# An f16 spectral tower on eight cores: six of eight scale loads issued by ScalarE, a PSUM bank of its own for the inverse's last fill, takes and transposes reordered

**Profile.** The page is one execution under the profiler, slowest core; times in us unless marked ns, Lnnn a source line. Parts: engine busy times, 40 slices in busy tenths (PEclk is TensorE's granted clock), DMA queues, the critical chain, the costliest instruction groups (busy, mean ns, idle before and its releaser), DMA issues.

```text
span 1183.2 us, 31065 instructions; the slowest of 8 cores (1174.3 to 1183.2 us)
## 1 busy us (share of the span) xinstructions
PE 917.2 (78%) x12953; PEld 592.3 (50%) x12953; DVE 575.4 (49%) x1083; ACT 637.5 (54%) x1118; POOL 496.0 (42%) x737
## 2 busy tenths in 40 slices
PE   5347897887888788888898888888894692975837
PEld 2124565675667566766676663332121352444724
DVE  4345554654556465556654652233103467446357
ACT  2245665664666566556665668788982521532220
POOL 3984367643568543687343532233200610320010
PEclk9556688996989899989888988999986555555558
DMA  6368787668776778876667744544422000000000
GB/s 159 81 122 133 169 155 153 129 119 177 126 172 125 129 142 161 183 147 125 135 121 145 127 119 123 126 105 114 125 49 63 7 1 1 1 1 1 1 0 10
DMA packets 216320, 120.67 MB, mean 102 GB/s; under 512 B 183586, under 2 KB 184914, under 8 KB 216180
## 3 DMA queue, kind: packets, MB, share of 16 engines
q1 hardware_dynamic: 216180, 118.68, 48.7%
HBM read 61.60 MB, written 10.89 MB: 61 GB/s over the span
## 4 chain that ended last, share of the span: by engine, by line
PE 37%; DVE 17%; ACT 17%; issue 9%; POOL 7%; SPq 6%; DMA 6%; ACTq 0%; DVEq 0%; POOLq 0%
PE bank L203 15%; ACT dev L729 4%; SPq L371 4%; ACT rows L786 4%; DVE dev L880 3%; PE bank L619 2%; POOL hidden L1099 2%; DMA scale<-rstd_dram 2%; ACT squares L718 2%; PE bank L1314 2%; DVE half_inv L862 2%; PE bank L581 2%; PE bank L606 2%; PE bank L480 2%; ACT half_inv L710 1%
## 5 line engine op out<-in xcount | busy, mean ns | idle before, releaser
L1099 POOL TENSOR_TENSOR hidden<-dev,hidden 128x512 f16<-128x512 f32 x160 | 189.8, 1186 | 359.0 <-ACT hidden L733 359.0
L729 ACT ACTIVATE dev<-dev,shift,gain 128x512 f32<-128x512 f32 x160 | 130.5, 816 | 220.5 <-DVE dev L880 220.5
L872 DVE TENSOR_SCALAR dev<-bank,bias 128x512 f32<-128x512 f32 x160 | 119.6, 748 | 158.7 <-PE bank L203 158.1
L880 DVE TENSOR_TENSOR dev<-dev,scale 128x512 f32<-128x512 f32 x160 | 129.1, 808 | 125.1 <-DMA scale<-rstd_dram 124.4
L718 ACT ACTIVATE squares<-dev 128x512 f32<-128x512 f32 x160 | 99.4, 621 | 76.4 <-DVE dev L872 75.8
L203 PE MATMUL bank<-inv_y,half_inv 104*128 104x256 f16 x768 | 120.4, 299 | 23.2 <-DVE half_inv L862 23.2
L203 PE MATMUL bank<-fwd_y,rows 128*128 128x52 f16 x1536 | 108.1, 230 | 34.0 <-DVE spec_y L884 20.1
L203 PEld LDWEIGHTS bank<-inv_y,half_inv 104*128 104x128 f16 x768 | 98.7, 149 | 65.9 <-DVE half_inv L862 30.4
L203 PE MATMUL bank<-hidden,conv_w 128*128 128x512 f16 x384 | 120.3, 427 | 1.1 <-issue 1.1
L203 PEld LDWEIGHTS bank<-fwd_y,rows 128*128 128x128 f16 x1536 | 100.8, 167 | 40.8 <-DVE spec_y L884 21.8
L480 PE MATMUL bank<-squares,mean_sel 128*32 128x64 f32 x2560 | 79.3, 249 | 40.0 <-ACT squares L718 37.1
(11 more groups left out here) (264 smaller groups left out, 1545.8 us busy)
## 6 DMA issues: line engine op xcount, KB each, us to landing
scale<-rstd_dram SPq DMA_DIRECT2D x160, 256.0 KB, 3.9
mix_w<-in_mix_w SPq DMA_DIRECT2D x16, 624.0 KB, 6.2
mix_w<-hidden SPq DMA_DIRECT2D x132, 64.0 KB, 2.0
rstd_dram<-rstd SPq DMA_DIRECT2D x160, 32.0 KB
spec_dram<-stage SPq DMA_DIRECT2D x32, 156.0 KB, 3.6
mixed<-spec_dram SPq DMA_DIRECT2D x16, 312.0 KB, 3.3
variants<-hidden SPq DMA_DIRECT2D x60, 64.0 KB, 2.0
rows<-hidden SPq DMA_TRANSPOSE x128
```

What stands on the lines that cost most here:

```text
L729: act.activation(chunk, chunk, ACT.Gelu if 1 <= P < LAYERS else ACT.Identity, bias=shift[:, P:P + 1], scale=gain[:, P:P + 1]).then_inc(s[" ...
L872: dve.tensor_scalar(dev_chunk(g, t), conv_bank(g, t)[:], 1 / W_SCALE, bias[:, P:P + 1], ALU.mult, ALU.add).then_inc(s["dev_ready"], 1)
L880: dve.tensor_tensor(d, d, scale[n % SCALES][:], ALU.mult).then_inc(s["normed"], 1)
L1099: pool.tensor_tensor(state[:, QCOLS + t * CHUNK:QCOLS + (t + 1) * CHUNK], dev_chunk(g, t), state[:, t * CHUNK:(t + 1) * CHUNK], ALU.subtra ...
```

**Starting point.**

| | us |
|---|---|
| median of 3 runs | 1188.33 |
| lowest, highest | 1184.24, 1188.44 |
| profiled execution, its own time | 1185.07 |
| its span, slowest core (core 2) | 1183.2 |
| spans of the eight cores | 1174.3 to 1183.2 |
| PE, ACT, DVE, POOL busy in the span | 917.2, 637.5, 575.4, 496.0 |

**Reference program.**

```python
def spectral_conv(x, w1, w2):                 # 12 x 12 low modes kept
    x_ft = jnp.fft.rfft2(x)
    ...                                       # einsum('bixy,ioxy->boxy') on the two corners
    return jnp.fft.irfft2(out_ft, s=(h, w))

h = layer_norm(x @ fc0_w + fc0_b, ln0_g, ln0_b)           # [images, 64, 64, 32]
for i in range(4):
    x1 = spectral_conv(h, w1, w2)
    x2 = jnp.einsum('bchw,oc->bohw', h, conv_w[i]) + conv_b[i]
    h = layer_norm(x1 + x2, ln_g[i], ln_b[i])             # over the 32 channels
    if i < 3:
        h = gelu(h)
h = gelu(h @ fc1_w + fc1_b)                               # 32 -> 128
h = gelu(h @ fc2_w + fc2_b)                               # 128 -> 64
h = h @ fc3_w + fc3_b                                     # 64 -> 1
...                                                       # then a two-layer token transformer
```

**Modification.**

`var_ps` of both halves now shares bank 6, and bank 7 is given to fill 3 of `inverse_w`. Fills 2 and 3 are multiplied together at (6, late). The takes of fill 3 come before the gelu and the normalize of t = 7. The takes of the forward transform are reordered at t = 2 and 3. ScalarE issues six of the eight scale loads of a slot, between its gelu and its f16 copy; SyncE keeps those that begin a half, behind the store of that half, which comes one chunk later. The last transpose of a slot moves to t = 0 of the next, and the high half of each transpose waits only for the high part of `hidden`. GpSimd's weight centering is spread otherwise over the chunks.

```diff
-    var_ps = [bank[6][:, 0:VARS], bank[7][:, 0:VARS]]
+    var_ps = bank[6][:, 0:VARS]
+    half_ps = (bank[2], bank[3], bank[2], bank[7])
...
-    TURN_AT = {4: 0, 5: 1, 6: 2, 7: 3}
+    TURN_AT = {4: 0, 5: 1, 6: 2}
+    TAKE_Y_AT = {2: (0, 1), 3: (2, 3)}
-    INVERSE_AT = {(5, 1): (0,), (6, 0): (1,), (6, 1): (2,), (7, 0): (3,)}
+    INVERSE_AT = {(5, 1): (0,), (6, 0): (1,), (6, 1): (2, 3)}
+    TAKE_INVERSE_AT, LAST_TAKE_AT = {5: (0,), 6: (1, 2)}, {6: (0, 1, 2, 3)}
+    TAKE_INVERSE_FIRST_AT = {7: (3,)}
-    STORE_AT = {1: 0, HALF_NCH + 1: 1}
+    STORE_AT = {2: 0, HALF_NCH + 2: 1}
+    CENTER_AT = ((), (0, 1, 2), (3, 4, 5), (6,))
...
+    def load_scale(engine, n):            # was sp's; its two waits now on the engine given
...
     def turn(g, f):
-            sp.wait_ge(s["h_ready"], NCH * g + 2 * f + 2)
-            for e in range(2):
+            for e, name in enumerate(("h_high", "h_ready")):
+                sp.wait_ge(s[name], NCH * g + 2 * f + 2)
...
     # sp_program, in the loop over t
-                if 0 <= NCH * g + t + AHEAD < NCH * SLOTS:
-                    load_scale(NCH * g + t + AHEAD)
                 if t in STORE_AT:
                     ...
+                n = NCH * g + t + AHEAD
+                if 0 <= n < NCH * SLOTS and n % HALF_NCH == 0:
+                    load_scale(sp, n)
+                if t == 0 and has_forward(g - 1):
+                    turn(g - 1, T_FILLS - 1)
...
     # pe_program
-            if f >= 2:
-                pe.wait_ge(s["inv_half"], D_FILLS * gd + f - 1)
+            if f == 2:
+                pe.wait_ge(s["inv_half"], D_FILLS * gd + 1)
-                mm = product(inv_ps[f % 2][0:SK * QI, j * 256:(j + 1) * 256],
+                mm = product(half_ps[f][0:SK * QI, j * 256:(j + 1) * 256],
...
-            if n == 0 and g > 0:
-                pe.wait_ge(s["var_read"], 2 * g + half - 1)
+            if n == 0 and 2 * g + half > 0:
+                pe.wait_ge(s["var_read"], 2 * g + half)
...
     # act_program, in the loop over t
+                for f in first_takes(g, t):
+                    half_high(g + 2, f)
                 if g >= 0:
-                    gelu_high(g, t)
+                    gelu(g, t)
+                if t in TAKE_Y_AT and has_forward(g - 1):
+                    spec_y_high(g - 1, TAKE_Y_AT[t][0])
+                n = NCH * g + t + AHEAD
+                if 0 <= n < NCH * SLOTS and n % HALF_NCH != 0:
+                    load_scale(act, n)
+                if g >= 0:
+                    high_h(g, t)
                 if following:
                     square(g + 1, t)
...
     # dve_program, in the loop over t
-                if t == FORWARD_W_AT and has_forward(g - 1):
-                    spec_y_low(g - 1, 3)
+                for f in first_takes(g, t):
+                    half_low(g + 2, f)
                 if g >= 0:
                     normalize(g, t)
...
```

More of the change, by code:

```diff
@@ L259, in has_forward, with takes, first_takes @@
         return 0 <= g < FORWARD
+    def takes(g, t):
+        return (TAKE_INVERSE_AT if g <= FORWARD else LAST_TAKE_AT).get(t, ()) if has_inverse(g + 2) else ()
+    def first_takes(g, t):
+        return TAKE_INVERSE_FIRST_AT.get(t, ()) if g <= FORWARD and has_inverse(g + 2) else ()
     def inverses(g, t, late):
@@ L312, in token_tower @@
     MIX_ORDER = (0, 2, 1)
+    def load_scale(engine, n):
+        g, t = divmod(n, NCH)
+        half, c = divmod(t, HALF_NCH)
+        engine.wait_ge(s["rstd_stored"], 16 * COPIES * (2 * g + half + 1))
+        if n >= SCALES:
+            engine.wait_ge(s["normed"], n + 1 - SCALES)
+        engine.dma_start(scale[n % SCALES][:], rstd_dram[half, c * WQ:(c + 1) * WQ].rearrange(
+            "q k x -> (q k) x").unsqueeze(1).to_broadcast([WQ * COPIES, CH // COPIES, CHUNK])).then_inc(scale_in[n % SCALES], 16)
     def sp_program(sp):
@@ L335, in store_rstd @@
                              ).then_inc(s["rstd_stored"], 16)
[L337 to L346, removed]
         def store_modes(g):
@@ L479, in add_var @@
                     c = (t % SQ) * CHUNK + j * 2 * VARS + x * VARS
-                    mm = nc.tensor.matmul(var_ps[half][CH * j:CH * (j + 1), :],
+                    mm = nc.tensor.matmul(var_ps[CH * j:CH * (j + 1), :],
                                           mean_sel[:, CH - WQ - row:2 * CH - WQ - row], squares[:, c:c + VARS],
@@ L574, in mix @@
                     pe.wait_ge(s["inv_half"], D_FILLS * (g + 3 - nq + 1) - 1)
-            if (n, half) == (1, 0) and has_inverse(g + 3):
-                pe.wait_ge(s["inv_half"], D_FILLS * (g + 3 - nq + 1))
             for k in (range(0, 7), range(7, KX))[half]:
@@ L709, in half_high @@
             act.wait_ge(s["inv_half_ps"], D_FILLS * (g - nq) + f + 1)
-            act.activation(half_view(g, 0, f), inv_ps[f % 2][0:SK * QI, :].rearrange(
+            act.activation(half_view(g, 0, f), half_ps[f][0:SK * QI, :].rearrange(
                 "p (e x j) -> p e x j", e=2, x=WQ * 4), ACT.Copy).then_inc(s["inv_half_high"], 1)
@@ L720, in square, with gelu @@
                            ).then_inc(s["square_ready"], 1)
-        def gelu_high(g, t):
-            P, i = divmod(g, nq)
+        def gelu(g, t):
+            P = g // nq
             if (g, t) == (0, 0):
@@ L731, in gelu_high, with high_h @@
                            ).then_inc(s["gelu_done"], 1)
+        def high_h(g, t):
             act.wait_ge(s["gelu_done"], 8 * g + t + 1)
-            act.activation(hidden[i][:, t * CHUNK:(t + 1) * CHUNK], chunk, ACT.Copy
+            act.activation(hidden[g % nq][:, t * CHUNK:(t + 1) * CHUNK], dev_chunk(g, t), ACT.Copy
                            ).then_inc(s["h_high"], 1)
@@ L811, in act_program @@
                     take_mix(g - 2, 0)
-                if has_forward(g - 1) and t == 2:
-                    spec_y_high(g - 1, 0)
-                if has_forward(g - 2) and not has_last_modes(g - 2) and t == 2:
                     take_mix(g - 2, 1)
+                if t in TAKE_Y_AT and has_forward(g - 1):
+                    spec_y_high(g - 1, TAKE_Y_AT[t][1])
                 if has_forward(g - 1):
[L817 to L821, removed]
                     if t == FORWARD_W_AT:
@@ L826, in act_program @@
                         take_variants(g - 1, VARY_AT[t])
-                for late in range(2):
-                    for f in inverses(g, t, late):
-                        half_high(g + 2, f)
+                for f in takes(g, t):
+                    half_high(g + 2, f)
                 if g > FORWARD:
@@ L848, in root_op @@
                     dve.wait_ge(s["rstd_ready"], n)
-                dve.tensor_scalar(var_eps[:], var_ps[half], EPS, None, ALU.add).then_inc(s["var_read"], 1)
+                dve.tensor_scalar(var_eps[:], var_ps, EPS, None, ALU.add).then_inc(s["var_read"], 1)
                 return
@@ L861, in half_low @@
             dve.wait_ge(s["inv_half_high"], D_FILLS * (g - nq) + f + 1)
-            dve.tensor_tensor(half_view(g, 1, f), inv_ps[f % 2][0:SK * QI, :].rearrange(
+            dve.tensor_tensor(half_view(g, 1, f), half_ps[f][0:SK * QI, :].rearrange(
                 "p (e x j) -> p e x j", e=2, x=WQ * 4), half_view(g, 0, f), ALU.subtract
@@ L1009, in dve_program @@
                     root_ops(g, t, range(2))
+                if t in TAKE_Y_AT and has_forward(g - 1):
+                    spec_y_low(g - 1, TAKE_Y_AT[t][0])
                 if has_forward(g - 2) and not has_last_modes(g - 2) and t == 2:
                     mix_low(g - 2, 0)
-                if has_forward(g - 1) and t == 2:
-                    spec_y_low(g - 1, 0)
-                if has_forward(g - 2) and not has_last_modes(g - 2) and t == 2:
                     mix_low(g - 2, 1)
+                if t in TAKE_Y_AT and has_forward(g - 1):
+                    spec_y_low(g - 1, TAKE_Y_AT[t][1])
                 if has_forward(g - 1):
[L1017 to L1020, removed]
                     if t == FORWARD_W_AT:
@@ L1026, in dve_program @@
                         take_variants(g - 1, VARY_AT[t])
-                for late in range(2):
-                    for f in inverses(g, t, late):
-                        half_low(g + 2, f)
+                for f in takes(g, t):
+                    half_low(g + 2, f)
                 if g == 0:
@@ L1128, in pool_program @@
                 if layer < LAYERS and quad < 2:
-                    piece, part = divmod(2 * t, NCH)
-                    center_weights(layer, 2 * quad + piece, part)
-                    center_weights(layer, 2 * quad + piece, part + 1)
+                    piece, step = divmod(t, HALF_NCH)
+                    for part in CENTER_AT[step]:
+                        center_weights(layer, 2 * quad + piece, part)
             if g + 3 < nq:
```

**Forecast.** The prediction took the kernel, from about 130 to 700 us, as bound by TensorE and the loop through the scales together; 28 + 8 - 6 - 4 = 26 us less gave 1162 us, range 1138 to 1188.

**Effect.** Run time went down by 1.3%.

| | before | changed |
|---|---|---|
| median, us | 1186.28 (4 runs) | 1170.41 (4 runs; 1167.94 to 1176.63) |
| ratio, 95% interval | | 0.9874 (0.9828 to 0.992) |
| profiled execution: its own time, span | 1185.07, 1183.2 | 1169.83, 1168.0 |
| spans of the eight cores | 1174.3 to 1183.2 | 1152.1 to 1168.0 |

The account below looks back on a forecast made before the run.

Parts of the forecast that it names:

- The prediction's first step: Slots from about 130 to 700 us: TensorE is busy 145.0 of 170 us, and what remains is waits.
- The inverse: 28 us forecast: TensorE's waits for the inverse's takes, 33.4 us: 25 us to go, about 28 us over all forward slots.
- The loads on ScalarE: 8 us of gain forecast: Scale loads at a slot's end skip SyncE's queue: some 40 us in 13 slots, perhaps 8 us reaching the end.
- 6 us in the head: While the head runs, 18 load issues on busy ScalarE, and squares and copies behind them, may cost 6 us.
- 4 us for the later store: The root's store comes one chunk later and both halves share a bank: a cost of 4 us.
- the way in which the prediction thought the kernel could end slower: ScalarE stands at a load whose root isn't stored, 2 us in each of 20 slots: 1206 us; slower 0.10.

**Why the prediction was near in time and wrong about the source.**

**The main cause.** The change won 16 us (ratio 0.9874, interval 0.9828 to 0.992) because the takes of the forward transform, the copies that bring its PSUM banks to SBUF, were put ahead of the takes of the mode mix on ScalarE and VectorE. (A slot is the pass of four images through the pipeline, some 39 us; the forward matmuls are those that read the transposed rows, four fills a slot, and a fill must wait until an earlier one is taken.) With that order alone put back, the changed kernel took 1192.3 us, 22 us more than with it, and was slower than the kernel before. The stretch from the first to the last forward matmul of a slot is 10.8 to 11.4 us in the seven kernels with the new order and 12.8 to 13.6 us in the four with the old one. With the order put back it grew from 11.2 to 13.6 us: about half of that is TensorE waiting, mostly for a take (1.4 us a slot in place of 0.2), and half is slower matmuls, as the mean granted clock in the stretch fell from 0.81 to 0.70. Of the 2.4 us, 1.4 us reached the slot. The prediction had no term for this reordering, though it is in the diff and TensorE's wait for those takes, 15.6 us in 510, was in the trace.

**Busy time, not waits.** The prediction's first step, that TensorE is busy 145.0 of 170 us "and what remains is waits", took the busy time as given. Over a slot TensorE's idle time did not change (5.8 us before and after, and 5.9 us with the order put back); its busy time fell from 33.6 to 32.2 us for the same matmuls and rose to 33.9 us with the order put back. Its time at 1.2 GHz, in place of 2.4, went from 7.7 to 5.2 us a slot, and to 10.1 us with the order put back. No run separates the clock from the waits that go before its falls.

**The inverse: 28 us forecast, 4 us measured.** The step "with a bank for fill 3 and its take put ahead, I expect some three quarters, 25 us, to go" was right about the waits, all 33.4 us before the inverse's matmuls went, and wrong to count them as time. 11.7 us came back before the mix, and with the bank and the order put back the kernel took 1174.8 us against 1170.4 us, with overlapping intervals. The second halves of the slots lengthened by 1.6 us and the first halves shortened by 1.7 us. TensorE only reached earlier the point where it waits, in the mode mix and for the last transposed rows, ahead of the first forward matmul.

**The loads on ScalarE: 8 us of gain forecast, 9 us of loss measured.** The step "ScalarE's issue takes away the queue, not the landing ... only a fraction, perhaps 8 us, should reach the end" has the wrong sign. With all loads back on SyncE the changed kernel took 1161.4 us; with this move as the only edit, the kernel before was 1.9% or some 23 us slower. VectorE's waits for scales did fall in that kernel, from 48.5 to 20.7 us, but in the changed one they are the same with the loads on either engine (29.5 and 29.4 us). Why it costs is read from the traces and not shown alone. From the first transpose issued to the first forward matmul it takes 24.4 us a slot in the kernel before and in the changed one with the loads on SyncE, and 25.6 to 26.5 us in five kernels with them on ScalarE, where they run in a queue of their own beside the transposes. But ScalarE also spends 0.52 us on each of the six issues, ahead of the f16 copy that the transposes wait for, and no run tells the two apart. The Trainium skill, "DMA: Bandwidth & Descriptors", section "Issuing engines are not separate DMA queues", says that transfers started by different engines run on the same 16 DMA engines and interleave, so that several issuers save only the issue time. This case agrees that a second issuer brings no more transport: from 130 to 640 us the DMA engines of a core moved 150 GB/s in the mean of the cores, with the loads on either engine.

**The costs: 6 us in the head, 4 us for the later store.** From the last forward slot to the last read-out of the variance the changed kernel took 167.5 us and the one with all loads on SyncE 164.9 us, so 2.6 us in place of 6. Over all kernels run, this stretch is 165.1 to 170.4 us with the loads on ScalarE and 164.9 to 166.6 us without. ScalarE did stand at a load whose root was not yet stored, the way in which the prediction thought the kernel could end slower, but only for 27.5 us in 4 waits over the whole run, none of them between 130 and 640 us, and not in each slot. The 4 us for the store and the shared bank were not tried alone; between 130 and 640 us TensorE shows no wait for the read-out of that bank.

**The sum.** 28 + 8 - 6 - 4 = 26 us were forecast and 16 measured. Taken back one at a time, the parts are worth 22 us for the forward takes, 4 for the inverse, 9 lost by the loads and 3 by the transposes' new place (1167.3 us without it, within the intervals), 14 in all. Such parts need not add up: the move of the loads cost 23 us as the only edit and 9 us beside the others. That the forecast came near is luck: the 24 us too much for the inverse and the 17 too much for the loads stood against the 22 left out and against costs put too high.

**What stays open.** Which link holds a slot at 38 us. With the last transposes made independent of the last chunks the kernel took 1191.1 us, with the mix in half the instructions 1167.0, and with both 1167.1; the first halves stayed at 20.9 us or more in all three, and the wait only changed its name. The single buffer of transposed rows closes a circle from the last forward matmul of a slot to the first of the next, but SyncE stood at a transpose for that matmul in only 2 to 11 of some 13 slots, and the load of the mixed modes stands ahead of the transposes in the same queue. A second buffer, another place for that load, and the scales' way through DRAM were not tried, nor was the new spread of GpSimd's weight centering.

**What to carry to other kernels.**

Ask of every wait where it will go when it is taken away. Here 33 us of waits before the inverse were worth 4 us or nothing, as they came back in front of the mix, and TensorE's idle time a slot stayed as it was. The waits that counted were the short ones between the forward matmuls, 1.4 to 1.7 us a slot: behind them the matmuls themselves ran slower. So compare busy time for the same instructions, and the granted clock, and not only the waits. A load moved to an idle engine's queue doesn't get past the transposes: look at what it may delay, on the DMA engines and in the issuer's own program, not only at who waits for it.

**What the runs showed of the hardware.**

- A fall of TensorE's clock in the midst of a busy stretch came with short waits there. Four kernels had a wait over 0.7 us between the forward matmuls in 402 of 408 slots, and the granted clock fell to 1.2 GHz in that stretch in 328; seven had one in 9 of 729 slots, and it fell in 37. After such a fall three matmuls of 128 x 512 took 1.46 us in place of 0.81.
- A run of small matmuls can stop in its midst with no semaphore to wait for. The profile puts it down to issue; the longest took 5.5 us, and 2.2 to 3.0 us ahead of the end of 78 of 82 such waits over 1 us began a packet of the instruction queue. With half the instructions in the mix these waits fell from 40.0 to 0.4 us in 510 us. The Trainium skill, "Runtime: NRT & Kernel Launch", section "Instruction fetch mechanics", says that a sequencer fetches its instructions in blocks of 16 KiB over a DMA queue of its own, mostly hidden. The packets here fit such blocks (1.69 MB in 103 packets, 16.4 KB each); hidden it was not here, with the DMA engines busy 77% of that stretch, and the measurement decides.
- The same 256 KB scale load took 3.4 us to land from SyncE's queue and 4.2 us from ScalarE's, in medians, in one kernel; those from SyncE are only the ones that begin a half.
